# Entries of the dense matrix written inside the first layer's scatter loop, and its zeros in the loop's first 30 turns

## What was changed

GpSimd's loop over the 49 turns becomes four: 12 turns as before, then turns 12 to 20, 21 to 36 and 37 to 48, each with four entry writes a turn, behind the scatters of tiles 1, 5, 9 and 13. Before each of the three it waits until the zeros of the next group are written. ScalarE copies a turn's four index and value columns into a single buffer of entries at the turn's start, after the four writes of the turn before have landed. 148 tiles are written in the loop, the other 26 beside `degrees`, none beside `combine` and `project`. The zeros are written in the first 30 turns, 1.25 MB a turn instead of 0.75 MB in all 49. The groups of the matrix lie in HBM with the lowest destinations first, and the loads of the matrix follow that order.

```diff
--- before.py
+++ after.py
@@ -25,6 +25,11 @@
 SKIPPED = float(2 ** 24)
 KEY = 2048.0
 TAIL_STEPS = 2 * TAIL_BATCH + 1
+ZERO_STEPS = 5
+WRITE_LATER = 7
+SLACK_TILES = 8
 BIG = 1e30
 WIDEST = 60.0
@@ -56,6 +61,18 @@
     g.rows = math.ceil(g.nodes / P)
     g.tail = g.tiles - g.tiles // RING * TAIL_BATCH
+    g.zero_turns = math.ceil(GROUPS * g.rows / ZERO_STEPS)
+    g.zeroed_after = [math.ceil((n + 1) * g.rows / ZERO_STEPS) for n in range(GROUPS)]
+    g.group_tiles = [g.turns * RING] + [int((g.first_dense + n * GROUP) * (g.edges / g.nodes) / P) - SLACK_TILES
+                                        for n in range(1, GROUPS)]
+    g.write_turns = [(at - g.tail) // TAIL_BATCH + WRITE_LATER for at in g.group_tiles] + [g.tiles // RING]
+    g.written_batches = g.tiles // RING - WRITE_LATER
+    assert all(after + 1 <= turn for after, turn in zip(g.zeroed_after, g.write_turns))
+    assert (g.turns * RING - g.tail) % TAIL_BATCH == 0
     g.untouched = math.ceil(g.first_dense / P) + 3
@@ -857,7 +874,7 @@
         return parts
-    in_buffer = {n: 16 * sum(1 + len(pieces(m)) for m in range(n % 3, n + 1, 3)) for n in range(loads)}
+    in_buffer = {n: 16 * sum(2 * len(pieces(m)) for m in range(n % 3, n + 1, 3)) for n in range(loads)}
     by_turn, rest = ends_by_turn(g)
     g.order = [b for t in sorted(by_turn) for b in by_turn[t]] + rest
     first_of_turn = {t: sum(len(by_turn[u]) for u in by_turn if u < t) for t in by_turn}
@@ -902,17 +919,23 @@
             @block.sync
             def _(sync):
                 by_step = g.matrix.rearrange("(q p n) a -> p q (n a)", p=P, n=GROUP)
+                def step_of(q):
+                    return (GROUPS - 1 - q // steps_of_group) * steps_of_group + q % steps_of_group
                 table_by_step = table[0:steps_of_group * P, :].rearrange("(q p) f -> p q f", p=P)
                 def load_steps(n):
                     if n >= 3:
                         sync.wait_ge(s.steps_used, n - 2)
-                    at, to = n * STEPS, last_step(n) + 1
-                    sync.dma_start(matrix[n % 3][:, 0:to - at, :], by_step[:, at:to, :]).then_inc(step_loaded[n % 3], 16)
+                    at = n * STEPS
                     for start, end in pieces(n):
-                        row = start % steps_of_group
+                        row, first = start % steps_of_group, step_of(start)
+                        sync.dma_start(matrix[n % 3][:, start - at:end - at, :], by_step[:, first:first + end - start, :]
+                                       ).then_inc(step_loaded[n % 3], 16)
                         sync.dma_start(table_rows[:, n % 3, start - at:end - at, :],
                                        table_by_step[:, row:row + end - start, :]).then_inc(step_loaded[n % 3], 16)
@@ -1728,6 +1751,7 @@
             tail_scrap = sbuf("tail_scrap", [P, 2, 3 * P])
             totals, again = sbuf("totals", [P, TAIL_BATCH]), sbuf("again", [P, TAIL_BATCH])
             tail_gates = sbuf("tail_gates", [P, TAIL_BATCH + 2])
+            entry_index, entry_value = sbuf("entry_index", [P, TAIL_BATCH], INT32), sbuf("entry_value", [P, TAIL_BATCH])
             gate_rows = psum("gate_rows", (P, 1024))
         cross_bank = [psum(f"cross_bank{n}") for n in range(2)]
         rows_bank = [psum(f"rows_bank{n}") for n in range(2)]
@@ -1735,7 +1759,8 @@
         names = [f"scattered{k}" for k in range(HALF)]
         with phase(nc, "kept", "x_loaded0", "x_loaded1", "row_loaded0", "row_loaded1", "own", "index_ready",
                    "issued", "matrices", "crossed", "cross_copied", "multiplied", "rows_ready", "counted",
-                   "values_ready", "tail_loaded", "tail_keyed", "tail_own", "gates_copied", "gates_ready", "gates_used", *names) as (block, s):
+                   "values_ready", "tail_loaded", "tail_keyed", "tail_own", "gates_copied", "gates_ready", "gates_used",
+                   "tail_entered", "entries_ready", *names) as (block, s):
             scattered = s[-HALF:]
             x_loaded, row_loaded = [s.x_loaded0, s.x_loaded1], [s.row_loaded0, s.row_loaded1]
@@ -1749,22 +1774,49 @@
                         pool.dma_start(spare[slot, part], zeros[:, 0:P]).then_inc(scattered[slot], 16)
                 for slot in range(HALF):
                     pool.wait_ge(scattered[slot], 32)
-                with pool.Fori(0, g.tiles // RING) as i:
-                    for k in range(RING):
-                        if k % HALF == 0:
-                            pool.wait_ge(s.index_ready, i * 2 + (k // HALF + 1))
-                        pool.wait_ge(s.rows_ready, i * RING + (k + 3))
-
-                        before = (k - COPIES) % HALF
-                        uses = (k - COPIES) // HALF + 1
-                        pool.wait_ge(scattered[before], i * 32 + 16 * (uses + 2))
-
+                def scatter(i, k):
+                    if k % HALF == 0:
+                        pool.wait_ge(s.index_ready, i * 2 + (k // HALF + 1))
+                    pool.wait_ge(s.rows_ready, i * RING + (k + 3))
+                    before = (k - COPIES) % HALF
+                    uses = (k - COPIES) // HALF + 1
+                    pool.wait_ge(scattered[before], i * 32 + 16 * (uses + 2))
+                    pool.sem_inc(s.issued, 1)
+                    nc.gpsimd.indirect_dma_start(
+                        support[k % COPIES],
+                        bass.IndirectOffsetOnAxis(ap=index[:, k // HALF, k % HALF:k % HALF + 1], axis=0),
+                        rows[:, k % HALF, :], None, compute_op=ALU.add,
+                    ).then_inc(scattered[k % HALF], 16)
+                def write_entry(i, v):
+                    if v == 0:
+                        pool.wait_ge(s.entries_ready, i - (g.write_turns[0] - 1))
                         pool.sem_inc(s.issued, 1)
-                        nc.gpsimd.indirect_dma_start(
-                            support[k % COPIES],
-                            bass.IndirectOffsetOnAxis(ap=index[:, k // HALF, k % HALF:k % HALF + 1], axis=0),
-                            rows[:, k % HALF, :], None, compute_op=ALU.add,
-                        ).then_inc(scattered[k % HALF], 16)
+                    nc.gpsimd.indirect_dma_start(
+                        g.matrix, bass.IndirectOffsetOnAxis(ap=entry_index[:, v:v + 1], axis=0),
+                        entry_value[:, v:v + 1], None,
+                        bounds_check=g.matrix.shape[0] - 1, oob_is_err=False).then_inc(g.matrix_written, 16)
+                if first_pass:
+                    with pool.Fori(0, g.write_turns[0]) as i:
+                        for k in range(RING):
+                            scatter(i, k)
+                    for n in range(GROUPS):
+                        pool.wait_ge(g.matrix_zeroed, 16 * g.zeroed_after[n])
+                        with pool.Fori(g.write_turns[n], g.write_turns[n + 1]) as i:
+                            for k in range(RING):
+                                scatter(i, k)
+                                if k % (RING // TAIL_BATCH) == 1:
+                                    write_entry(i, k // (RING // TAIL_BATCH))
+                else:
+                    with pool.Fori(0, g.tiles // RING) as i:
+                        for k in range(RING):
+                            scatter(i, k)
                 for slot in range(HALF):
                     pool.wait_ge(scattered[slot], 16 * (g.tiles // HALF + 2))
                 pool.wait_ge(s.index_ready, g.tiles // HALF + 1)
@@ -1784,20 +1836,21 @@
                     later += [(g.half_offset_dram[:], g.half_offset[:]),
                               (g.half_base_float_dram[:], g.half_base_float[:])]
-                def tail(i):
+                def tail(i, zero):
                     if not first_pass:
                         return
-                    piece = g.matrix.rearrange("(i p z) a -> p i (z a)", p=P, i=g.tiles // RING)[:, bass.ds(i, 1), :]
-                    sync.dma_start(piece.rearrange("p i z -> p (i z)"), zeros[:, 0:piece.shape[2]]
-                                   ).then_inc(g.matrix_zeroed, 16)
+                    if zero:
+                        piece = g.matrix.rearrange("(i p z) a -> p i (z a)", p=P, i=g.zero_turns)[:, bass.ds(i, 1), :]
+                        sync.dma_start(piece.rearrange("p i z -> p (i z)"), zeros[:, 0:piece.shape[2]]
+                                       ).then_inc(g.matrix_zeroed, 16)
                     sync.wait_ge(s.tail_keyed, i + 1)
                     for tile, flat in ((tail_source, g.tail_source_flat), (tail_dst, g.tail_dst_flat)):
                         sync.dma_start(tile[:], flat[0:1, bass.ds(i * (TAIL_BATCH * P), width)]
                                        .to_broadcast([P, width])).then_inc(s.tail_loaded, 16)
-                def loads(i):
-                    tail(i)
+                def loads(i, zero):
+                    tail(i, zero)
                     for h in range(2):
```

(64 more changed lines are left out.)

## The computation

```python
def _L0_gnn_ref(x, edge_row, edge_col, edge_val, W, b):        # N=6250, E=100000 used, F=256
    support = segment_sum(edge_val[:, None] * x[edge_col], edge_row, num_segments=N)
    return relu(concatenate([x, support], axis=1) @ W + b)

# _L1_gnn_ref: two graph attention layers (4 heads of 64, then 1), softmax over the edges of a destination
# _L2_gnn_ref: segment_sum(edge_weight * (x @ weight + bias)[src], dst)
# _L3_gnn_ref: three GCN layers with the gates sigmoid(relu(edge_weight1 @ mw1 + mb1) @ mw2 + mb2)

src, dst: 100000 random edges, sorted by dst
x = _layernorm(x + _L0_gnn_ref(x, src, dst, edge_weight, ...))
x = _layernorm(x + _L1_gnn_ref(x, edge_index, ...))
x = _layernorm(x + _L2_gnn_ref(x, ..., src, dst, edge_weight))
x = _layernorm(x + _L3_gnn_ref(x, edge_index, edge_weight1, ...))
```

## The kernel as it stood

| | |
|---|---|
| median of 3 runs | 9146.43 us (9123.77 to 9147.62) |
| the profiled execution | 9143.35 us, span 9141.8 us |
| POOL (GpSimd) busy | 5438.5 us, 59% |
| PE (TensorE) busy | 6286.6 us, 69% |
| DVE (VectorE) busy | 3560.6 us, 39% |
| scatter-adds of the first layer, L1763 | 784, 1227.3 us busy, mean 1565 ns |
| entry writes, L2020 | 174, 966/972/1362 ns min/median/max, from 1706.0 to 2107.1 us |

### Its profile

How to read it: one execution, slowest core, us unless ns; L and a number is a source line. 1 busy time by engine, 2 the same in 40 slices (tenths; PEclk the granted TensorE clock), 3 DMA queues, 4 the chain that set the end, 5 groups by cost and what they waited for, 6 DMA issues and landing times. The chain is left out here.

```text
span 9141.8 us, 123553 instructions
## 1 busy us (share of the span) xinstructions
PE 6286.6 (69%) x30334; PEld 4670.8 (51%) x30334; DVE 3560.6 (39%) x14062; ACT 1549.6 (17%) x5141; POOL 5438.5 (59%) x5207
## 2 busy tenths in 40 slices
PE   3777777453688886666665555556788678877776
PEld 2444444352455554555554455554565555555554
DVE  4555555242555554444443222322222222222333
ACT  2333333111111111122221221221000000000000
POOL 4777777713466664655554555554666566655665
PEclk8888888676788887555555777777888888888887
DMA  8888788322333332222222333334555455544553
GB/s 252 185 154 157 154 156 161 74 92 66 87 95 94 95 94 71 65 68 66 65 68 68 89 91 91 91 89 129 158 172 166 144 161 170 166 148 154 161 170 114
DMA packets 648599, 1108.59 MB, mean 121 GB/s; under 512 B 137592, under 2 KB 421802, under 8 KB 645802
## 3 DMA queue, kind: packets, MB, share of 16 engines
q0 software_dynamic: 308624, 580.24, 28.4%
q1 hardware_dynamic: 337434, 498.74, 16.8%
q10 hardware_dynamic: 2304, 26.74, 0.7%
HBM read 873.82 MB, written 231.47 MB: 121 GB/s over the span
## 5 line engine op out<-in xcount | busy, mean ns | idle before, releaser
L898 POOL DMA_INDIRECT rows<-gcn_rows,index x1824 | 1728.8, 948 | 1156.3 <-issue 519.8
L1432 POOL DMA_INDIRECT rows<-gat_rows,index x1568 | 1508.4, 962 | 1097.6 <-issue 492.7
L1763 POOL DMA_INDIRECT support<-rows,index x784 | 1227.3, 1565 | 369.4 <-DMA support<-rows,index 200.5
L984 PEld LDWEIGHTS bank<-onehots,rows 128*128 128x128 f32 x7296 | 1028.5, 208 | 752.8 <-issue 731.9
L984 PE MATMUL bank<-onehots,rows 128*128 128x128 f32 x7296 | 1092.7, 295 | 461.6 <-issue 276.2
L1563 PE MATMUL bank<-onehots,rows 128*128 128x128 f32 (+1 forms) x4704 | 1042.0, 362 | 528.0 <-DVE rows L1639 366.6
L1563 PEld LDWEIGHTS bank<-onehots,rows 128*128 128x128 f32 (+1 forms) x4704 | 790.4, 221 | 767.6 <-issue 405.7
L674 POOL DMA_INDIRECT rows<-norm,index x784 | 745.5, 951 | 583.3 <-issue 262.4
L730 PE MATMUL bank<-onehots,rows 128*128 128x128 f32 x3136 | 540.0, 339 | 292.2 <-DVE onehots L761 249.1
L730 PEld LDWEIGHTS bank<-onehots,rows 128*128 128x128 f32 x3136 | 515.1, 250 | 327.0 <-DVE onehots L761 266.5
L1872 PE MATMUL rows_bank<-x_window,cross 128*128 128x256 f32 x1568 | 616.1, 484 | 48.0 <-ACT cross L1856 47.5
(11 more groups left out here) (321 smaller groups left out, 8456.9 us busy)
## 6 DMA issues: line engine op xcount, KB each, us to landing
matrix<-matrix SPq DMA_DIRECT2D x72, 1024.0 KB
edge_space<-gcn_rows SPq DMA_DIRECT2D x102, 512.0 KB
dst_row<-in_dst_flat SPq DMA_DIRECT2D x100, 512.0 KB
source_row<-in_src_flat SPq DMA_DIRECT2D x99, 512.0 KB
matrix<-zeros SPq DMA_DIRECT2D x49, 768.0 KB
alpha<-matrix SPq DMA_DIRECT2D x36, 1024.0 KB
rows<-gcn_rows,index POOLq DMA_INDIRECT x1824
support<-zeros ACTq DMA_DIRECT2D x16, 1632.0 KB, 27.6
```

The source lines that it names most:

```text
L898: nc.gpsimd.indirect_dma_start(rows[:, k, :], None, table, bass.IndirectOffsetOnAxis(ap=index[:, k:k + 1], axis=0),).then_inc(gathered[k], 16)
L984: done = nc.tensor.matmul(by_chunk(banks[h])[:, c, :], rows[:, k, c * P:(c + 1) * P], onehots[:, k, :], start=first and c == 0, stop=final ...
L1432: nc.gpsimd.indirect_dma_start(rows[:, k, :], None, table, bass.IndirectOffsetOnAxis(ap=index[:, k:k + 1], axis=0),).then_inc(gathered[k], 16)
L1763: nc.gpsimd.indirect_dma_start(support[k % COPIES], bass.IndirectOffsetOnAxis(ap=index[:, k // HALF, k % HALF:k % HALF + 1], axis=0), rows ...
```

## A guess before measuring

GpSimd's scatter-adds were taken to set the loop's pace, 2.0 us a tile. Combine and project -145, degrees +6, loop +93, zeros 0: sum -46, 9,100 us; range 9,010 to 9,205.

## Measured

Slower: a run takes 0.94% more time than it did.

The changed kernel takes 9228.59 us (median; 9212.18 to 9241.81). Against runs of the kernel before on the same chips it is slower: ratio 1.0094, 95% interval 1.0083 to 1.0105. The profiled executions span 9243.5 us after and 9141.8 before.

What follows compares the result with a forecast made beforehand.

Steps and rivals of the forecast that it cites:

- What the loop could hide: Scatter loop: four writes take 5.1 us of GpSimd a turn, waits on landing 4.3; estimated +2.5 us in 37 turns, +93 us.
- The bubble of the single buffer: Loop, turn's start: ScalarE refills the one entry buffer only after the fourth write lands, next rows come late; some 4 us.
- the slower case: Loop: write 5.1 us plus bubble some 4, less 4.3 of waits, +4.8 x 37 = +178, about 9,200 us; slower: 0.25.
- Packets in the queue of the scatters: Loop: the writes' packets go through the queue whose landings gate the scatters; within the +2.5 us a turn, no own size.
- Zeros in 30 turns: Loop: zeros move from 49 turns to 30, about the same bytes a turn's group needs; 0 us.
- What comes back behind the loop: Combine and project: 153 writes, 194 us, go away; about 145 us come off the path; degrees gets 26 for 21, +6.

## Looking back

### Why the forecast of a faster kernel was wrong

The forecast was 9,100 us, 46 below the kernel before: 145 us off `combine` and `project`, 6 on `degrees`, and 2.5 us on each of 37 turns of the scatter loop, 93 us. The chip took 9228.59, 83 more than before. The main cause: GpSimd was already the engine that sets the loop's pace, with about 2 us to spare in a turn of 16 scatters and 32 us, and the four writes put 5.3 to 5.8 us of instructions and, through the single entry buffer, another 2.6 us of idle time into it. Turns 12 to 48 went from 31.89 to 38.55 us, 37 x 6.66 = 246 us, and the loop as a whole took 258 us more, against 170 us won behind it. Without the loop's writes the changed kernel took 8971.04 us (0.9813 of the kernel before), with them 1.0094: they cost 0.0281 of the kernel, 257 us, and leaving the later phases gave back 0.0187, 171 us.

**What the loop could hide: this step failed first.** The prediction put the four writes and their side effects at 2.5 us a turn. It read 173.8 us of waits for landings, in 650 scatters, as 4.3 us of a turn in which writes could run for nothing. Most of that is no wait. Before each scatter there are 0.30 us of idle time at the least, and the profile names for it whatever semaphore came last, a landing in half of the cases: over 0.30 us each, the waits booked to landings come to 71 us, not 173.8. The scatters stand 1.85 us apart at best, 16 make 29.6 us, and only 2.3 us of the turn were left, in one place, before tile 14 (2.12 us of idle time there, 0.30 nearly everywhere else). A write with its gap is 1.32 us at best and 1.45 on average, four of them 5.3 to 5.8. Of the 2.3 us the writes used 1.75 (the idle time before tile 14 fell from 2.12 to 0.37), so a turn grew by 5.8 - 1.75 and the bubble of the next paragraph. With that bubble gone and all writes kept, a turn took 36.01 us, 4.1 more than before. With an instruction on GpSimd in the place of each write that moves nothing and adds about 1 us, it took 34.64, 3.0 more than with neither.

**The bubble of the single buffer: mechanism right, put in the wrong sum.** The four writes of a turn take their indices and values from one small buffer. The prediction said that ScalarE would wait at a turn's start for the fourth write, lose its lead, and bring the next rows late, at up to 4 us a turn; but it took 2.5 us for this and the writes together and kept their plain addition, +4.8 us a turn, for the less likely case in which the kernel would be slower (9,200 us). The two add, since both sit on GpSimd's own sequence: the idle time before a turn's first scatter is 2.92 us, 2.62 more than the fixed gap. Refilling the four columns one by one, each behind its own write, brought it to 0.30 and the kernel from 1.0094 to 0.9982 of the kernel before. The repair is worth 102 us and makes the change about level with the kernel before. Even the slower case, 178 us on the loop, was short of 246: its bubble of 4 us was too large, but it took off 4.3 us of waits, of which 2.3 were there and 1.75 were used, and its writes were 5.1 us and not 5.8.

**Packets in the queue of the scatters: not a cost that shows.** The prediction feared that the writes' packets delay the landings that gate the scatters. The transfer engines' share fell from 0.81 to 0.66 in the loop, and the waits for landings, over the fixed 0.30 us each, from 71 to 11 us in 1,300 us. With the one-by-one refill four writes made the turn 4.35 us longer than no writes, less than the 5.5 us that they put between the scatters on GpSimd, so no cost beyond GpSimd's time is left. A write begun at 1417.92 us had landed at 1420.35, 1.4 us after its instruction ended. The Trainium skill (Perfetto Trace Analysis, "DMA Instruction — SWDGE (GPSIMD)") says that the profile's end of such an instruction is when its descriptors are made, not when the data has moved; the trace agrees, with those 1.4 us.

**Zeros in 30 turns: put at nothing, and nearly so.** With the zeros moved but no writes in the loop, its first 12 turns took 1.1 us more each, the next 18 0.7 more, the last 19 1.1 less, and the loop ended 4 us later than before.

**What comes back behind the loop: right in kind, too small.** The prediction said that the writes hold up `combine` and `project` and that some 145 us of their 194 us come off, less 6 us for more writes in `degrees`, so 139. In the traces the two phases take 275 us, from `combine`'s first load to the first reduction behind `project`, where they took 453, 178 less; `degrees` takes 9 more; together 170. The prediction credited the stalled stretches with work worth 27 us and a load and code of 20 us, together 47 of the 194; what was left of the 194 was 16. No run shows the two parts by themselves. This is the term that went the kernel's way, and it is 31 us off, where the loop's is 165 us off (258 against 93).

**Why the writes stalled the phases beside which they ran.** Not because the code ran there for the first time: begun ten blocks later in the kernel before, they stalled the later blocks, and the time was the same (ratio 1.0005). It is that they run back to back: one in 1.27 us stalled everybody, TensorE at 16 matmuls in 40 us; one at a time, each begun when the last had landed, 2.92 us after it or later, stalled nobody (118 matmuls in 20 us, and `combine`'s 50 blocks in 160 us against 287). Whether the pace or the number of writes under way counts is not told apart. In the loop of the changed kernel a write comes every four scatters, 8.7 us apart or more, and no such stall is seen. What fills up is open. It isn't the transfer engines' time, which is 2% used. What seems to arrive late are signals from TensorE. In the kernel before its matmuls for the product of `combine`'s second block ended at 1762.0 us; VectorE, whose next instruction reads it, was free from 1776.5 and began at 1817.06, after a wait that the profile books to "remote". ScalarE began at 1839.46 to copy what TensorE had finished at 1777.8, and VectorE at 1861.86 to read the third product, finished at 1781.1. They come in the order in which TensorE did the work, 22.4 us apart. The way back is prompt: VectorE's sum ended at 1818.92, and TensorE began on it at 1818.98.

```profile
1760.98 1.03 PE L2968 MATMUL product<-bottom,aggregate_left 128*128 128x256 f32 x4
...
1776.58 1.22 PE L2939 MATMUL turned<-identity,support_sum 128*128 128x128 f32 x4 [13.73 <-DVE support_sum L3009]
...
1779.31 1.77 PE L2968 MATMUL product<-bottom,aggregate_left 128*128 128x256 f32 x4
...
1818.50 0.42 DVE L3009 TENSOR_TENSOR support_sum<-two_sums 128x256 f32<-128x256 f32 x1
1818.98 1.22 PE L2939 MATMUL turned<-identity,support_sum 128*128 128x128 f32 x4 [33.76 <-issue]
...
1839.46 0.37 ACT L2883 COPY left<-turned 128x256 f32<-128x256 f32 x1 [43.85 <-DMA tail_dst<-in_dst_tail]
...
1861.86 0.42 DVE L3036 TENSOR_TENSOR out<-product,bias 128x256 f32<-128x256 f32 x1 [42.94 <-remote]
```

(Timeline of the kernel before, beside `combine`. By the code ScalarE waits there for TensorE alone, not for the DMA that the row names.) The Trainium skill (SBUF — State Buffer, "Who interferes with whom") says that a DMA never contends with a compute engine. That is said of the ports; here VectorE stood up to 42.94 us and ScalarE up to 43.85 beside a burst of DMAs from GpSimd, and for the time of such a phase the measurement decides.

### What to carry to other kernels

Before work is put on an engine "in its gaps", look at the gaps one by one: take the distance between starts of like instructions, and if it is the same all along the loop, that distance is the engine's own pace and there is no gap, whatever releaser the idle time is booked to. A buffer that is refilled for a whole batch once all of the batch before has landed makes its producer wait for the last item to land, here 13.3 us a turn, of which 2.6 reached GpSimd; refill each piece behind its own consumer. And side work by small indirect DMAs hurt its neighbours here when it ran back to back: in `combine` one write per landing ran beside full-speed compute, 47 of them in its 190 us. A kernel with that many writes left beside each phase and the rest elsewhere was not run.

### What the runs showed of the hardware

- GpSimd's indirect DMAs follow each other with 0.30 us of idle time at the least: 1.54 + 0.30 us at best for a scatter-add of 128 rows of 1 KB, 0.97 + 0.30 for 128 elements of 4 bytes beside the later phases, out of the large index table, and 1.02 + 0.30 in the loop, out of the four-column buffer (1.15 on average there).
- A burst of such 4-byte writes, 1.27 us apart, left VectorE waiting up to 42.94 us in front of products of TensorE and let the transfer engines be 2% busy; with the same writes paced by their landings VectorE waited 3.9 us at most. The cause behind it is open.
- An iota of 128 x 1024 integers has a span of 1.58 us that overlaps the scatter before it, and adds 0.9 us to the distance between the two scatters around it: its span is no measure of what it adds, the distance of its neighbours is.
